# Two partial-sum additions as accumulating DMAs, a ring of eight state buffers, and softplus' last step on VectorE in a selective-scan kernel

**Profiler page.** How to read it: one execution, slowest core, us unless ns; L and a number is a source line. 1 busy time by engine, 2 the same in 40 slices (tenths; PEclk the granted TensorE clock), 3 DMA queues, 4 the chain that set the end, 5 groups by cost and what they waited for, 6 DMA issues and landing times.

```text
span 2436.6 us, 30543 instructions
## 1 busy us (share of the span) xinstructions
PE 2248.4 (92%) x10140; PEld 1898.7 (78%) x10140; DVE 2228.7 (91%) x2104; ACT 1614.4 (66%) x3763; POOL 2117.4 (87%) x1090
## 2 busy tenths in 40 slices
PE   8999999999999999999999999999989887788879
PEld 7777878888788877888778877888768765666767
DVE  1389999999999999999999999999999999998892
ACT  1367667866677667776677667776677666765550
POOL 0189889999899999999899999999899989999870
PEclk9999999999999999999999999999989987998989
DMA  7454444433455344534454334644345332532342
GB/s 228 143 200 111 136 138 171 154 131 130 140 190 159 122 156 164 168 126 152 140 182 163 117 127 150 207 136 149 116 161 162 133 98 72 185 125 88 113 140 96
DMA packets 133178, 352.15 MB, mean 145 GB/s; under 512 B 38733, under 2 KB 43341, under 8 KB 131549
## 3 DMA queue, kind: packets, MB, share of 16 engines
q1 hardware_dynamic: 110254, 298.28, 37.1%
q10 hardware_dynamic: 22768, 51.93, 6.4%
HBM read 339.14 MB, written 11.02 MB: 144 GB/s over the span
## 4 chain that ended last, share of the span: by engine, by line
PE 32%; DVE 27%; POOL 19%; issue 12%; ACT 10%; ACTq 0%; DMA 0%; DVEq 0%; SPq 0%; POOLq 0%
DVE scan L1317 14%; POOL st L1544 10%; PE ubank L649 5%; POOL st L1552 5%; PE ubank L622 5%; PE late L703 5%; DVE st L1329 4%; DVE ubank L1298 3%; ACT scan L1149 3%; DVE scan L1327 3%; ACT L1238 3%; PE scan L622 2%; PE gbank L601 2%; ACT L1153 2%; POOL st L1558 1%
## 5 line engine op out<-in xcount | busy, mean ns | idle before, releaser
L1544 POOL TENSOR_TENSOR st<-w_sb,bc 128x1024 f32<-128x1024 f32 x512 | 1199.0, 2357 | 113.7 <-PE gbank L666 100.8
L1317 DVE TENSOR_TENSOR_SCAN scan<-scan,st 128x1024 f32<-128x1024 f32 x512 | 1167.5, 2288 | 35.6 <-POOL st L1544 23.5
L1149 ACT ACTIVATE scan<-delta,A_sb 128x255 f32<-128x255 f32 x2048 | 846.0, 459 | 0.1
L1552 POOL TENSOR_TENSOR st<-st 128x1024 f32<-128x1024 f32 x255 | 601.0, 2357 | 24.5 <-DVE st L1329 14.5
L649 PE MATMUL ubank<-h,wt 128*128 128x256 f32 x2048 | 473.4, 385 | 24.4 <-ACT qg L1238 24.1
L622 PE MATMUL ubank<-h,wt 128*128 128x256 f32 x1712 | 420.1, 402 | 77.3 <-ACT qg L1238 69.8
L649 PEld LDWEIGHTS ubank<-h,wt 128*128 128x128 f32 x2048 | 395.1, 193 | 84.0 <-ACT qg L1238 28.2
L622 PEld LDWEIGHTS ubank<-h,wt 128*128 128x128 f32 x1712 | 338.3, 201 | 153.7 <-ACT qg L1238 104.5
L1329 DVE TENSOR_TENSOR st<-scan,bc 128x1024 f32<-128x1024 f32 x384 | 453.7, 1207 | 0.0
L703 PE MATMUL late<-yg,wt 128*128 128x256 f32 x1792 | 407.3, 387 | 24.5 <-DVE x L1354 21.9
L703 PEld LDWEIGHTS late<-yg,wt 128*128 128x128 f32 x1792 | 347.4, 194 | 76.7 <-DVE x L1354 24.8
(11 more groups left out here) (221 smaller groups left out, 2332.1 us busy)
## 6 DMA issues: line engine op xcount, KB each, us to landing
wt<-in_W_in SPq DMA_DIRECT2D x256, 512.0 KB, 3.7
wt<-in_W_out SPq DMA_DIRECT2D x132, 512.0 KB, 3.7
wt<-in_cond_W SPq DMA_DIRECT2D x64, 512.0 KB, 3.6
bc<-bc_rows ACTq DMA_DIRECT2D x64, 512.0 KB, 6.6
wt<-G_tiles SPq DMA_DIRECT2D x32, 512.0 KB, 4.3
wt<-in_ffn_B SPq DMA_DIRECT2D x20, 512.0 KB, 3.7
xb<-in_x SPq DMA_DIRECT2D x8, 1024.0 KB, 6.1
x<-in_x ACTq DMA_DIRECT2D x28, 256.0 KB, 3.7
```

The costliest lines, as they stand in the source:

```text
L1149: last = fn(t[:, k, 1:T], delta[:, c, 1:T], ACT.Exp, scale=A_sb[:, col:col + 1])
L1317: v_.tensor_tensor_scan(Tps[q % 2][:, :], Tps[q % 2][:, :], x_, 0.0, ALU.mult, ALU.add).then_inc(scan_done, 1)
L1544: tt(st[:, n % ST_RING, :, :], w_sb[:, i % 2:i % 2 + 1, :].to_broadcast([P, NQ, T]), bc[:, 0, q * NQ:(q + 1) * NQ, :], ALU.mult).then_inc( ...
L1552: tt(st[:, n % ST_RING, :, :], st[:, n % ST_RING, :, :], st[:, (n - 1) % ST_RING, :, :], ALU.add).then_inc(add_done, 1)
```

**Starting point.**

| | before |
|---|---|
| time, median of 3 (lowest to highest) | 2437.41 us (2436.84 to 2438.94) |
| the profiled execution: its own time, its span | 2438.53 us, 2436.6 us |
| TensorE (PE) busy | 2248.4 us, 92% |
| VectorE (DVE) busy | 2228.7 us, 91% |
| GpSimd (POOL) busy | 2117.4 us, 87% |
| ScalarE (ACT) busy | 1614.4 us, 66% |
| mean granted TensorE clock | 0.964 of full speed |
| moved by DMA | 352.15 MB, 145 GB/s |

**Task.**

```python
delta = jax.nn.softplus(dt @ Wdt.T + dt_bias)

def step(state, xs):
    d_t, B_t, C_t, u_t = xs
    dA = jnp.exp(d_t[..., None] * A)
    state = dA * state + (d_t * u_t)[..., None] * B_t[:, None, :]
    y_t = jnp.einsum('bdn,bn->bd', state, C_t)
    return (state, y_t)
...
y = jnp.swapaxes(ys, 0, 1) + u * D_param
y = y * jax.nn.silu(gate)
return y @ W_out.T
...
for e in range(N_EXPERTS):
    y = x @ lora_A[e].T @ lora_B[e].T
    out = out + w_full[:, e:e + 1] * y
```

**Patch.**

- The ring of state tiles has eight places in place of six. The product of quarter 1 goes into the ring as the others do.
- `add_first` is gone from VectorE. A DMA issued by GpSimd adds product 0 onto product 1 inside SBUF (`add_dma(i, 1)`), GpSimd adds that onto product 2 (`add`), and a second such DMA adds the result onto product 3 (`add_dma(i, 3)`). GpSimd folds the sum of slot i-1 in slot i, behind the issue of that slot's first DMA. The last slot has neither second DMA nor fold, as before.
- GpSimd's `delta_add` is gone. ScalarE makes |x|, exp and ln into `delta`, and VectorE ends softplus with one operation, max(x, 0) + delta, that reads x from PSUM (`delta_sum`, 128 x 512). The relu pass of ScalarE is gone.
- VectorE's order is scan 0, mul 0, scan 1, mul 1, scan 2, scan 3, mul 2, mul 3, in place of scan 0, scan 1, mul 0, mul 1, add, scan 2, and so on.
- The loads of B's rows for the next sequence are issued by ScalarE from slot 14 on, in place of slot 15.
- To make room in SBUF, the scratch tile of softplus and the constant `sel` are gone, and `wT` lies in `la`. The expert weights are spread by two matmuls of 64 output rows (a broadcast column of the identity) in place of one of 128 rows. The weight tiles of the conditioning jobs 2 and 3 from sequence 3 on, whose matmuls are split over two slots, are loaded in two halves.

```diff
 Y_RING = 24
-ST_RING = 6
+ST_RING = 8
...
 
+def divided(job):
+
+    return job[0] == "cond" and job[1] > 2 and job[2] in (2, 3)
+
+
 def job_tiles(job):
 
     kind, b, k = job
     if kind == "cond":
-        return [("cond", b, k)]
+        return [("cond2" if divided(job) else "cond", b, k)]
...
-    for job in (late_job(i), None if i and small_begun(i - 1) else small_job(i), small_begun(i), half_job(i)):
+    for job in (late_job(i), small_job(i)):
         if job:
             tiles += job_tiles(job)
+    if small_begun(i):
+        tiles += [("cond1",) + small_begun(i)[1:]]
+    if half_job(i):
+        tiles += job_tiles(half_job(i))
...
 TILES += TAIL_TILES
+BEGUN = [small_begun(i)[1:] for i in range(CHUNKS) if small_begun(i)]
...
-        sel = sb("sel", [E, EG])
...
-        tmp = sb("tmp", [P, 2, 2, T])
...
-        wT = sb("wT", [E, T])
+        wT = la[0:E, :]
...
         add_done = sem("add_done")
+        acc_st = [sem(f"acc_st{i}") for i in range(2)]
...
+            if kind in ("cond1", "cond2"):
+                return cond_W[k][:, 0:PAIRS] if kind == "cond1" else cond_W[k][:, PAIRS:]
...
             def cond_begin(o, j, m):
-                n = TILE_NO[("cond", j, m)]
+                n = TILE_NO[("cond1", j, m)]
                 pe.wait_ge(*loaded(n))
                 for k in range(PAIRS):
                     last = mm(o, wt[:, n % W_RING, k, :], xb[:, k, :], start=(k == 0), stop=False)
                 return last
 
             def cond_chunk(o, j, m, first=0):
-                n = TILE_NO[("cond", j, m)]
+                n = TILE_NO[("cond2" if first else "cond", j, m)]
                 pe.wait_ge(*loaded(n))
                 for k in range(first, KH):
-                    mm(o, wt[:, n % W_RING, k, :], xb[:, k, :], start=(k == 0), stop=False)
+                    mm(o, wt[:, n % W_RING, k - first, :], xb[:, k, :], start=(k == 0), stop=False)
                 if m == 0:
...
             def sum_states(i):
-                pe.wait_ge(add_done, 3 * i + 3)
+                pe.wait_ge(add_done, 2 * i + 2)
...
             def weights_b(m, o):
-                return mm(o, sel[:, m * P:(m + 1) * P], wT[:, :], start=True, stop=True)
+                for e in range(2):
+                    pick = ident[0:E, 2 * m + e:2 * m + e + 1].to_broadcast([E, ER])
+                    last = mm(o[e * ER:(e + 1) * ER, :], pick, wT[:, :], start=True, stop=True)
+                return last
...
-                    first = PAIRS if job in SMALL_NO and small_begun(i - 1) else 0
+                    first = PAIRS if divided(job) else 0
                     cond_chunk(o[:, 0:T], b, k, first).then_inc(inc, 1)
...
+                if job[1] >= 4:
+                    act.wait_ge(*made(("wb", job[1] - 4, 1)))
                 fn(la[:, :], home(job)[:, 0:T], ACT.Copy, scale=2.0).then_inc(ev_inc(job), 1)
...
-            def dt_evac(job):
-                b, j = job[1], job[2]
+            def softplus(b, j):
+
                 n = 8 * b + j
-                act.wait_ge(*made(job))
-                if n >= 2:
-                    act.wait_ge(dadd_done, n - 1)
-                o = home(job)[:, :]
-                fn(delta[:, 2 * j:2 * j + 2, :].rearrange("p c t -> p (c t)"), o, ACT.Relu)
-                fn(tmp[:, j % 2, :, :].rearrange("p c t -> p (c t)"), o, ACT.Abs).then_inc(ev_inc(job), 1)
-
-            def softplus(b, j):
-                n = 8 * b + j
-                flat = tmp[:, j % 2, :, :].rearrange("p c t -> p (c t)")
-                act.wait_ge(*emptied(("dt", b, j)))
+                flat = delta[:, 2 * j:2 * j + 2, :].rearrange("p c t -> p (c t)")
+                act.wait_ge(*made(("dt", b, j)))
+                fn(flat, home(("dt", b, j))[:, :], ACT.Abs).then_inc(sp_step, 1)
+                act.wait_ge(sp_step, 3 * n + 1)
                 fn(flat, flat, ACT.Exp, scale=-1.0).then_inc(sp_step, 1)
-                act.wait_ge(sp_step, 2 * n + 1)
+                act.wait_ge(sp_step, 3 * n + 2)
                 fn(flat, flat, ACT.Ln, bias=1.0).then_inc(sp_step, 1)
...
+                    if b + 3 < B:
+                        act.wait_ge(*made(("cond", b + 3, 7)))
                     fn(wT[:, :], o[0:E, 0:T], ACT.Copy).then_inc(ev_inc(job), 1)
...
                 if q == 0:
-                    act.wait_ge(dadd_done, 8 * b + c // 2 + 1)
+                    act.wait_ge(delta_done, 8 * b + c // 2 + 1)
...
-                        if prev and prev[0] not in ("wout", "wb", "B", "lg", "ms"):
+                        if prev and prev[0] not in ("wout", "wb", "B", "lg", "ms", "dt"):
...
-                if c == 15 and b < LAST:
-                    for q in range(3):
-                        load_B(b + 1, q)
                 decay(i, 2)
...
+                if c == 14 and b < LAST:
+                    load_B(b + 1, 0)
+                    load_B(b + 1, 1)
                 if c == 15 and b < LAST:
                     load_C(b + 1, 1)
-                    load_B(b + 1, 3)
...
+                if c == 14 and b < LAST:
+                    load_B(b + 1, 2)
                 if i + 1 < CHUNKS:
                     decay(i + 1, 0)
+                    if c == 14 and b < LAST:
+                        load_B(b + 1, 3)
                     if c == 15:
...
+            def delta_sum(b, j):
+                job = ("dt", b, j)
+                n = 8 * b + j
+                d = delta[:, 2 * j:2 * j + 2, :].rearrange("p c t -> p (c t)")
+                dve.wait_ge(sp_step, 3 * n + 3)
+                v_.scalar_tensor_tensor(d, home(job)[:, :], 0.0, d, ALU.max, ALU.add).then_inc(delta_done, 1)
+                dve.wait_ge(delta_done, n + 1)
+                dve.sem_inc(ev_inc(job), 1)
...
-                if q == 1:
-                    v_.tensor_tensor(Tps[1][:, :], Tps[1][:, :], cq, ALU.mult).then_inc(prod_done, 1)
-                else:
-                    v_.tensor_tensor(plane(n), Tps[q % 2][:, :], cq, ALU.mult).then_inc(mul_done, 1)
-
-            def add_first(i):
-                dve.wait_ge(prod_done, i + 1)
-                dve.wait_ge(mul_done, 4 * i + 1)
-                v_.tensor_tensor(plane(4 * i + 1), Tps[1][:, :], plane(4 * i), ALU.add).then_inc(mul_done, 1)
+                v_.tensor_tensor(plane(n), Tps[q % 2][:, :], cq, ALU.mult).then_inc(mul_done, 1)
...
+            delta_sum(0, 0)
+            delta_sum(0, 1)
...
                     take_late(i - 1)
                 if weigh:
                     soft_max_step(b - 1, 0)
+                mul(i, 0)
+                if weigh:
+                    soft_max_step(b - 1, 1)
                 scan(i, 1)
+                for n, j in softplus_of(i):
+                    delta_sum(n, j)
                 if i:
                     take_rest(i - 1)
-                if weigh:
-                    soft_max_step(b - 1, 1)
-                mul(i, 0)
                 if weigh:
                     soft_max_step(b - 1, 2)
                 mul(i, 1)
                 if weigh:
                     soft_max_step(b - 1, 3)
-                add_first(i)
+                scan(i, 2)
                 if weigh:
                     soft_max_step(b - 1, 4)
-                scan(i, 2)
-                if weigh:
-                    soft_max_step(b - 1, 5)
                 if i:
                     for v in u_chunks(i - 1):
                         for k in range(TAPS - 1):
                             conv_tap(v, k)
+                if weigh:
+                    soft_max_step(b - 1, 5)
                 if c == 13 and b < LAST:
...
             def weight(i):
                 b, c = split(i)
-                pool.wait_ge(dadd_done, 8 * b + c // 2 + 1)
+                pool.wait_ge(delta_done, 8 * b + c // 2 + 1)
                 pool.wait_ge(u_done, i + 1)
                 tt(w_sb[:, i % 2, :], delta[:, c, :], u_sb[:, i % U_RING, :], ALU.mult).then_inc(w_done, 1)
 
             def dbu(i, q):
+
                 b, c = split(i)
                 n = 4 * i + q
                 if c == 0:
                     pool.wait_ge(B_ld[q], 16 * (b + 1))
                 if q == 0:
                     pool.wait_ge(w_done, i + 1)
-                if q == 2 and i:
-                    pool.wait_ge(mul_done, 4 * i - 2)
-                if q == 1 and i >= 2:
+                if q == 3 and i >= 2:
                     pool.wait_ge(id_mm, i - 1)
                 tt(st[:, n % ST_RING, :, :], w_sb[:, i % 2:i % 2 + 1, :].to_broadcast([P, NQ, T]),
                    bc[:, 0, q * NQ:(q + 1) * NQ, :], ALU.mult).then_inc(dbu_done, 1)
 
-            def add(i, k):
+            def add_dma(i, k):
+
                 n = 4 * i + k
+                pool.wait_ge(mul_done, n + 1)
                 if k == 3:
-                    pool.wait_ge(add_done, 3 * i + 1)
+                    pool.wait_ge(add_done, 2 * i + 1)
+                pool.dma_start(st[:, n % ST_RING, :, :], st[:, (n - 1) % ST_RING, :, :], accum_op=ALU.add
+                               ).then_inc(acc_st[k // 2], 16)
+
+            def add(i):
```

(64 more changed lines are left out.)

**Effect.** Change in run time: -0.21%.

| | before | after |
|---|---|---|
| median of 11 runs (lowest to highest) | 2438.46 us (2436.84 to 2442.09) | 2433.76 us (2420.32 to 2440.62) |
| the profiled execution: its time, its span | 2438.53 us, 2436.6 us | 2440.62 us, 2438.7 us |
| VectorE, GpSimd busy | 2228.7, 2117.4 us | 2145.0, 1964.5 us |
| TensorE, ScalarE busy | 2248.4, 1614.4 us | 2253.0, 1595.4 us |
| DMA | 352.15 MB, 145 GB/s | 485.85 MB, 199 GB/s |

After to before is 0.9979 (95% interval 0.9970 to 0.9989): some 5 us faster, where 68 us were forecast. The work left VectorE and GpSimd as planned; the time did not follow. The runs now also spread over 20 us, against 5 before, and the profiled execution after is the slowest of them, so that its total says nothing of 5 us; its slots are what to read.

A forecast was written before the change was run, and what follows sets the result against it. VectorE was taken as the limit, TensorE close behind until 1900 us. Savings of 22 us after 1900 us and 45 of 88 us before it sum to 67 us, giving 2370 us, range 2338 to 2425.

The forecast's parts named there:

- the first term: Slots after 1900 us, VectorE the limit alone: 0.88 us less a slot, some 22 us over 26 slots.
- the second: Slots before 1900 us: 88 us off VectorE, of which 45 us counted, since TensorE's work there stays.
- VectorE as the limit, with TensorE close behind: Up to 1900 us VectorE is busy 1750 of 1820 us and sets the mid-run pace; TensorE is busy 1730.
- the slots that TensorE fills: Before 1900 us, only 90 us of TensorE's time is idle, unevenly spread; in the fullest slots TensorE becomes the limit.
- The price list: Profile rows pricing the moved work: VectorE loses a 156.6 us addition and gains 64 softplus ends near 673 ns, about 43 us.
- the 113 us of the sum: VectorE's net saving: 156.6 us of additions removed, about 43 us of softplus ends added; 0.88 us a slot.
- Spreading the expert weights: On TensorE, twice as many matmuls for this add a few microseconds.
- the break-even of 1.5 us: GpSimd gives up some 382 us and takes on 255 DMA issues; it breaks even at 1.5 us each, less expected.
- the strongest way to a slower kernel: Issuing an accumulating DMA holds GpSimd 2.5 us or more, its slot exceeds 17.5 us, time about 2470 us; slower chance 0.09.
- The fold comes later in its slot, still about when TensorE has done its late job: GpSimd's fold of the state sum moves later in the slot, but still about when TensorE finishes its late job.
- the DMA engines are only 46% busy and the results are wanted some 6 us later: Transfers have slack: a 512 KB load lands in 3.7 us, adding ones take longer, results wanted some 6 us later.

**Why the prediction was wrong: the gain was made in most slots and given back in four.**

**The forecast was 2370 us, range 2338 to 2425; the measured time is 2433.8 us, after 2438.5 before.** (A slot is the time from one gated output of VectorE to the next.) The main cause is that the change's savings were real where nothing else was late, and were lost in slots 9, 11, 12 and 14 of each of sequences 1 to 4, where TensorE came to wait: slots 6 to 8 went from 17.2 to between 16.0 and 16.1 us, but slot 12 from 16.8 to 22.7, slot 14 from 17.2 to 20.2, slot 11 from 19.3 to 21.2 and slot 9 from 17.2 to 18.3 us. The sum had two terms, 22 us less in the last 26 slots and 45 us less ahead of them. In the profiled executions the last 26 slots took 22.3 us less (436.0 for 458.4), and all ahead of them 28 us more (1945.7 for 1917.7): the first term was met and the second failed. Three edits that touch only the order of two loads, the engine of one tiny conversion and the place of the fold in two slots, with all the DMA additions kept, brought the kernel to 2379.3 us.

**VectorE as the limit, with TensorE close behind: right where no hand-over came late.** Where it had no late partner a slot became 1.1 to 1.2 us shorter; in sequence 7, the last, where TensorE has room, 16 slots took 269 us for 287. In slots 1 to 4 of sequences 2 to 4, where TensorE's late job is the long one, the slots became only 0.2 to 0.5 us shorter (17.1 to 17.3 us), as forecast for the slots that TensorE fills.

**The price list: right in its rows, short in one total.** The removed addition was 1.22 us a slot, the softplus end that came in measured 673 ns, as forecast from a neighbour. Yet VectorE's busy time fell by 84 us and not by the 113 us of the sum: 16 us of the difference are an index conversion that became longer (below), and 10 us or so are records that overlapped before and no longer do. Spreading the expert weights by eight matmuls of 64 rows cost nothing. The issue of an adding DMA held GpSimd 0.94 us, and fold and input terms beside it became longer (1590 ns for 1271, 2606 for 2357). All told GpSimd's busy time fell by 153 us where 375 us of additions had gone (601 us became 308, and the 81 us for delta went), which makes 0.87 us for each of the 255 issues, under the break-even of 1.5 us. That an issue holds GpSimd for 2.5 us or more, the strongest way to a slower kernel, did not come; the 2470 us that went with it had no working.

**"The fold comes later in its slot, still about when TensorE has done its late job": the step that failed.** It fits slots whose late job is 32 matmuls and whose half job is short. In slot 11 the late job is 18 matmuls and the half job another 18; in sequence 2 TensorE had done its late job 9.2 us into the slot and the fold ended at 13.1 us, where before the state sum began at 7.2 us and waited for nothing. So TensorE stood 4.01 us before the state sum, and after that its clock was granted 0.72 over 5 us, so that 16 matmuls ran 5.30 us for 3.62. What hangs on the half job was not followed to its end: the loads for the next conditioning wait for it, and the loads of Wx stand behind them in SyncE's list. TensorE had wanted Wx 9.9 us after its issue; now it wanted it some 4.5 us after, while the first tile took 8.6 us to land (6.5 before; means of four sequences). So TensorE waited 4.37 us in slot 12, and VectorE 7.07 us for TensorE. With Wx issued ahead of the conditioning loads, and nothing else changed, slot 12 took 16.0 us and the kernel 2412.7 us: 21 us less than the changed kernel.

**A cost that was in no term of the sum: VectorE's index conversion.** The top-2 indices (128x16) are made floats once in slot 11 of seven sequences. By the new order this falls beside GpSimd's pair of input terms, and it ends when they end: in sequence 2 at 907.27 and 907.22 us. It took a median of 0.67 us before, and after 3.4 to 3.5 us in six of the seven; in the seventh, with no GpSimd instruction beside it, 0.15 us. Done by ScalarE in 0.2 us, with nothing else changed, it took slot 11 from 21.2 to 18.9 us and the kernel to 2418.3 us: 15 us. The Trainium skill, "SBUF — State Buffer", section "Who interferes with whom", says of VectorE and GpSimd that "only the shared port pair causes contention, and it's an exclusive lock", and names copies and casts among VectorE's operations that can ask for it. The ends of this conversion agree with that rule: in all 13 cases, before and after, in which it met a GpSimd instruction under way, it ended 0.03 to 0.05 us after the end of one. VectorE's multiplications show nothing of it, as they took 1.21 us with GpSimd at work beside them and without; no run here looks at the port itself.

**That the DMA engines are only 46% busy and the results are wanted some 6 us later: half right.** The share rose to 0.76, the weight loads landed in 4.2 us for 3.7, and the adding DMAs in 5.5 us, close to the 6 us that were allowed, so that GpSimd waited 31.7 us for landings ahead of the fold and 23.0 us ahead of its addition. By the Trainium skill, "DMA: Bandwidth & Descriptors", section "Anatomy of one DMA — SWDGE (gpsimd) path", 512 KB would take an estimated 2.0 + 1.2 = 3.2 us; the adding DMA measured 5.5 us, and the measurement decides. With each of them cut to half its size, half of the two sums left out, the kernel took 2409.9 us: halving the transfers gave back 24 us, in traffic and landing time together. So beside the late hand-over and the conversion the transfers are a cause of their own. Since the three edits reached 2379.3 us with all the traffic in place, much of its cost was probably paid through the waits that they took away; no run has both the edits and the halved transfers, so this is argued and not shown.

**What a simple cure did.** To fold ahead of the issue of the slot's first adding DMA in every slot gained nothing: 2434.6 us. It healed slot 12 and made slots 9 and 11 worse (20.4 and 22.2 us), as GpSimd's waits for the two landings rose from 55 to 136 us. GpSimd's list is a chain through two landings a slot; of the two orders tried one makes the fold late and the other the first DMA.

Open: slots 9 (18.3 us) and 14 (20.2 us, 18.8 at best) were healed by none of the runs; in slot 14 the fold waits for a landing while the loads of B are under way, and whether their new place in slot 14 is the reason was not tried. No run put back a part of the change by itself (the order of VectorE's list, the weight tiles loaded in halves, the place of B's loads), so what each of them gives or costs is not shown.

**What to carry to other kernels.**

When work is taken from an engine that is full in a pipeline of fixed lists, the mean of a stretch tells what can be gained, but the slots that differ tell what will be: write down for each kind of slot when every hand-over comes before and after, and follow what hangs on the last one through the lists of the loads. Replacing an addition by an adding DMA moves its price from busy time to latency, here from 2.36 us of GpSimd to 0.94 us and a landing of 5.5 us, so each such DMA wants independent work of that length behind it in the issuing engine's list. A table of the slot lengths shows which slots lose; the busy shares of long windows hid them.

**What was not expected of the hardware.**

A conversion of 128x16 numbers on VectorE, alone 153 ns, lasted until GpSimd instructions that were under way had ended. Before, GpSimd's fold beside it ended at 891.98 us and the conversion at 892.01:

```profile
890.71 1.27 POOL L1558 TENSOR_TENSOR st<-st 128x512 f32<-128x512 f32 x1
...
891.33 0.68 DVE L1404 CAST tixf<-tix 128x16 f32<-128x16 uint32 x1
```

After, it took 3.4 us beside a pair of back-to-back GpSimd operations, and a median of 4.6 us with the fold moved ahead, where three of them follow each other: it came through at the end of the last and not of the first (the two of one pair ended at 904.93 and 907.22, the conversion at 907.27). ScalarE did it in 0.2 us beside the same pair. The multiplications of VectorE took 1.21 us beside such GpSimd operations (302 of them wholly) and without any (63).

The eight matmuls of 64 output rows that spread the expert weights took 1.08 us together, with a median record of 374 ns; before, four of 128 rows with the same median took 1.13 us. The two halves of a pair start 7 ns apart by the records:

```profile
925.23 1.08 PE L775 MATMUL late<-la,ident 8*64 8x256 f32 x8
```
